# One VectorE instruction of 1024 tokens per field product, in place of two of 512

## What was changed

`multiply` issues one tensor_tensor over all 1024 tokens of a product, where it issued two over 512 each, and signals `prod_ready[k]` once for it. The four places that count `prod_ready` (SyncE's arrays, TensorE's reduction, ScalarE's copies of the transposes, and the product itself) use half the count; all of them waited for both halves before.

```diff
@@ build_arrays (SyncE) @@
-                        sp.wait_ge(prod_ready[LAST_USE[a]], 2 * (quarter - ROOMS[a] + 1))
+                        sp.wait_ge(prod_ready[LAST_USE[a]], quarter - ROOMS[a] + 1)
@@ hidden (TensorE) @@
-                pe.wait_ge(prod_ready[k], 2 * quarter + 2)
+                pe.wait_ge(prod_ready[k], quarter + 1)
@@ keep_transposes (ScalarE) @@
-                        act.wait_ge(prod_ready[LAST_USE[0]], 2 * (quarter - 1))
+                        act.wait_ge(prod_ready[LAST_USE[0]], quarter - 1)
@@ multiply (VectorE) @@
-                for g in range(2):
-                    lo, hi = g * GT, (g + 1) * GT
-                    nc.vector.tensor_tensor(prod[0:rows, quarter % 2, k, lo:hi], operands[0][:, lo:hi],
-                                            operands[1][:, lo:hi], ALU.mult).then_inc(prod_ready[k], 1)
+                nc.vector.tensor_tensor(prod[0:rows, quarter % 2, k, :], operands[0], operands[1], ALU.mult)\
+                  .then_inc(prod_ready[k], 1)
```

## The computation

```python
e = jnp.stack([tbl_0[ids[:, 0]], ..., tbl_38[ids[:, 38]]], axis=1)      # (1024, 39, 32)
conv1 = einsum('bid,bjd,ijk->bkd', e, e, W1)       # all pairs of fields, 128 outputs
hidden1, final1 = conv1[:, :64], conv1[:, 64:]
conv2 = einsum('bid,bjd,ijk->bkd', e, hidden1, W2)
z = sum over d of concatenate([final1, conv2], axis=1)
h = relu(concatenate([z, dense_ctx], 1) @ W_top1 + b_top1)
h = relu(h @ W_top2 + b_top2)
y = h @ W_top3                                     # (1024, 1)
```

## Where the time went without the edit

| | kernel before |
|---|---|
| profiled execution | 466.8 us, span 464.7 us |
| TensorE (PE), busy | 423.3 us (91%) |
| VectorE (DVE), busy | 368.3 us (79%), 617 instructions |
| ScalarE (ACT), busy | 261.4 us (56%) |
| GpSimd (POOL), busy | 292.0 us (63%), 272 instructions |
| products of VectorE (L920) | 448 instructions of 512 tokens, mean 683 to 693 ns, 290.0 us in all |
| mean granted TensorE clock | 0.974 of full speed |

### Its profile

How to read it: one execution, slowest core, us unless ns; L and a number is a source line. 1 busy time by engine, 2 the same in 40 slices (tenths; PEclk the granted TensorE clock), 3 DMA queues, 4 the chain that set the end, 5 groups by cost and what they waited for, 6 DMA issues and landing times.

```text
span 464.7 us, 12885 instructions
## 1 busy us (share of the span) xinstructions
PE 423.3 (91%) x5266; PEld 312.0 (67%) x5266; DVE 368.3 (79%) x617; ACT 261.4 (56%) x534; POOL 292.0 (63%) x272
## 2 busy tenths in 40 slices
PE   1765988998999999997999999999799899999997
PEld 1544455666777777767777677768677577778787
DVE  4997899999778959869677968897696977879431
ACT  3814046773666656652666647663566657663651
POOL 5777777788777788777777887778777730000000
PEclk9997799999999999997999999999899999999999
DMA  8943776665455655553355554666255554555000
GB/s 247 403 89 107 201 197 176 191 200 152 119 167 167 175 163 141 170 175 97 106 166 166 163 174 121 175 169 182 62 150 174 151 156 130 152 161 170 2 1 0
DMA packets 32633, 70.52 MB, mean 152 GB/s; under 512 B 10888, under 2 KB 16976, under 8 KB 32448
## 3 DMA queue, kind: packets, MB, share of 16 engines
q1 hardware_dynamic: 22864, 64.45, 44.7%
q0 software_dynamic: 8576, 4.41, 5.8%
q10 hardware_dynamic: 1136, 0.86, 0.7%
HBM read 13.44 MB, written 0.00 MB: 29 GB/s over the span
## 4 chain that ended last, share of the span: by engine, by line
POOL 55%; PE 21%; issue 17%; DMA 2%; DVE 2%; ACT 2%; SPq 1%; DVEq 0%
POOL x L380 55%; PE acc L444 8%; PE gram L461 4%; PE misc L472 3%; PE fresh L430 2%; DVE prod L920 1%; DMA arrays<-xt 1%; PE misc L503 1%; SPq L359 1%; PE misc L493 1%; PE misc L495 1%; PE misc L482 1%; DVE tok L889 1%; DMA ids<-in_ids 1%; ACT tok L630 1%
## 5 line engine op out<-in xcount | busy, mean ns | idle before, releaser
L380 POOL DMA_INDIRECT x<-in_tbl,ids x268 | 291.8, 1089 | 84.7 <-issue 81.4
L444 PE MATMUL acc<-prod,w_pair 117*32 117x256 f32 (+1 forms) x3584 | 205.6, 384 | 8.1 <-DVE prod L920 6.8
L444 PEld LDWEIGHTS acc<-prod,w_pair 117*32 117x32 f32 (+1 forms) x3584 | 112.9, 111 | 92.2 <-issue 14.9
L920 DVE TENSOR_TENSOR prod<-arrays 117x512 f32<-117x512 f32 x192 | 123.7, 683 | 20.6 <-DMA arrays<-xt 20.6
L920 DVE TENSOR_TENSOR prod<-xt,arrays 117x512 f32<-117x512 f32 x192 | 124.4, 687 | 12.3 <-DMA arrays<-xt 11.9
L461 PE MATMUL gram<-x_apart,tok 128*103 128x156 f32 x512 | 74.7, 299 | 0.1
L461 PEld LDWEIGHTS gram<-x_apart,tok 128*103 128x103 f32 x512 | 68.4, 170 | 3.3 <-issue 3.3
L670 ACT ACTIVATE m_sum<-gram 64x640 f32<-64x640 f32 (+1 forms) x62 | 42.3, 683 | 43.6 <-PE gram L461 38.5
L675 ACT ACTIVATE g_sum<-gram 32x384 f32<-32x384 f32 (+2 forms) x155 | 63.2, 408 | 1.8
L642 ACT ACTIVATE x_apart<-tok 32x312 f32<-32x312 f32 x128 | 60.0, 469 | 1.9
L653 ACT ACTIVATE xt<-fresh 117x512 f32<-117x512 f32 x64 | 34.8, 594 | 46.1 <-PE fresh L430 44.8
(11 more groups left out here) (76 smaller groups left out, 217.9 us busy)
## 6 DMA issues: line engine op xcount, KB each, us to landing
arrays<-xt SPq DMA_DIRECT2D x288, 156.0 KB
left<-xt SPq DMA_DIRECT2D x64, 156.0 KB
x<-in_tbl,ids POOLq DMA_INDIRECT x268, 2.4
prod<-in_head_tables SPq DMA_DIRECT2D x4, 512.0 KB, 7.7
prod<-in_head_ids SPq DMA_DIRECT2D x3, 512.0 KB, 8.4
w_layer<-in_w_layer SPq DMA_DIRECT2D x1, 1280.0 KB, 15.4
kept_ids<-in_kept_ids ACTq DMA_DIRECT2D x6, 128.0 KB
prod<-in_head_ids SPq DMA_DIRECT2D x2, 256.0 KB, 5.6
```

The costliest lines, as they stand in the source:

```text
L380: pool.indirect_dma_start(out=x[:, part % RING, i, :], out_offset=None, in_=ap[f"tbl_{f}"], in_offset=bass.IndirectOffsetOnAxis(ap=ids[:, ...
L444: last = nc.tensor.matmul(acc[s * D:(s + 1) * D, half * ACC:(half + 1) * ACC], w_pair[0:rows, k, half * HH:(half + 1) * HH], by_s[:, s, :, :],
L920: nc.vector.tensor_tensor(prod[0:rows, quarter % 2, k, lo:hi], operands[0][:, lo:hi], operands[1][:, lo:hi], ALU.mult).then_inc(prod_ready ...
```

## A guess before measuring

GpSimd's gathers were taken to set the pace until 376 us. Longer waits add 32 us to 465.6, shorter runs of products return about 3, TensorE's tail stays: 494 us, range 456 to 530.

## Measured

The edit cost 10.1% of the run time.

With one instruction of 1024 tokens per product the kernel took 510.94 us (median of 4 runs, 508.67 to 513.24), against 464.82 us for the kernel before in the same comparison: the ratio is 1.1014, with a 95% interval of 1.0915 to 1.1113. It is 46.1 us slower. All ratios are taken over runs in the faster of two states that executions show, each against the kernel before in the same comparison, so they can differ a little from the quotient of the medians given.

A forecast was written before the change was run, and what follows sets the result against it.

The forecast's parts named there:

- GpSimd's gathers, not VectorE, bound the kernel where the change acts: Until 376 us, GpSimd sets the pace: its gathers hold 55% of the chain that ended last, VectorE 2%.
- 16 us were forecast: VectorE's work over the kernel: the change saves it 16 us, nearly all off the path.
- a product would repeat every 1.13 us instead of 1.20: VectorE's products: about 0.07 us less each, so one instruction should repeat every 1.13 us, an estimate.
- the step between the engines: Products and gathers running in step, one each per 1.25 us; claimed to break because 1.24 us no longer fits.
- happens to match: Where both engines run in step: the products' 1.25 us was said to match the gather's 1.24 us by chance.
- some 120 gathers meeting products: Gathers arriving inside a product wait 0.57 us on average instead of 0.30; with some 120, this adds 32 us.
- Shorter runs of products give back about 3: Gathers beside back-to-back products: shorter runs of products were to return about 3 us.
- the work behind the last gather would stay: TensorE's tail after 376 us was claimed to stay.
- The way to the other side: Step holds or shorter runs release gathers sooner: 13 us off gathers' waits before 376 us, 453 us; faster by over 2%: 0.13.

## Looking back

### Why the prediction was right, and which term was mis-sized

The main cause of the 46.1 us: GpSimd's gathers, which set the pace until the last of them, wait for VectorE's product instructions, and with one long instruction per product more of them wait, and longer. The same 268 gathers were busy 291.8 us before and 340.4 us after, the last of them ended 48.5 us later (376.95 to 425.50 us), and the span behind it was 87.8 and 85.9 us. With the gathers of tiles 2 to 7 left out, the two forms of the product took 452.43 us each.

- That GpSimd's gathers, not VectorE, bound the kernel where the change acts, was right: their share of the chain grew from 55% to 64%, while VectorE worked 18.4 us less (16 us were forecast) and the kernel became slower. That the shorter work is off the path is what the two kernels without late gathers show: the same 452.43 us with VectorE busy 364.4 and 349.7 us.
- That a product would repeat every 1.13 us instead of 1.20 was right: starts in the kernel after lie at 201.25, 202.38 and 203.52 us.
- That the step between the engines, one gather to each product, would break was right. Before, products and gathers shared a period of 1.25 us in long stretches and a gather took 0.94 us; after, inside a run of products, a gather takes 1.96 us and begins every 2.26 us, two products. From the boundary at which a gather gets through to the start of the next gather it is 1.21 us, so with a product every 1.13 us the next one comes 0.07 us behind a boundary. That the 1.25 us of two halves "happens to match" a gather's 1.24 was not a good reading: without late gathers the two halves took 1.20 us, so beside gathers the products ran 0.05 us slower, at the gathers' pace. With a small turn (a transpose of 64 columns) behind each long instruction, products came every 1.26 us, most gathers inside a run took 0.95 us again, and the kernel took 493.46 us, 17 us less than without the turn although VectorE was busy 27.7 us more. As the turn adds both time and a boundary, it stays open which of them restores the step.
- The mis-sized term is "some 120 gathers meeting products", each with 0.57 us of wait instead of 0.30, 32 us in all. The gathers' busy time grew by 48.6 us. The term has the same gathers wait in both kernels, but before the change most gathers met their products in step and did not wait: only 52 took 1.0 us or more, against 113 after it. Of the 40 us above 0.94 us per gather before, 20 us lay in 8 gathers that took 2.1 us and over, and the other 44 waited 0.44 us each; after, 8 us lay in 3 such gathers, and 110 waited 0.73 us each. The mean over a random arrival was the wrong model as well: 43 of those 110 began just behind a product's start and waited nearly a whole product, 1.96 - 0.94 = 1.02 us. So the loss was 46.1 us where about 28 were forecast, and 511 us still lies in a range that was wide, 456 to 530.
- The prediction had the two prices in one term, and they are two. Cutting each product at 896 tokens instead of 512, with the same pace and the same work, kept gathers at 0.94 us inside the runs and still took 481.89 us, against 465.27 us for halves with the same single signal: a gather that meets the start of a run falls into the long piece and takes about 1.55 us. By the gathers' busy time in the kernel with the added turns, the regained step is worth 340.4 - 318.7 = 21.7 us of the 48.6, and 26.9 us are left with the long instruction; this split is rough and not shown, as the turns also add boundaries and lengthen the runs, and 11 gathers there took 2.1 us and over.
- "Shorter runs of products give back about 3" is not isolated by any run; the fall from 20 to 8 us in gathers of 2.1 us and over points the same way and is larger. That the work behind the last gather would stay was nearly right: 87.8 and 85.9 us, and 84.9 with two halves and one signal, so the small difference is not due to the merged instruction. The way to the other side, 453 us with the step unbroken, did not happen: with a product every 1.13 us gathers took 1.96 us.
- That the products' signals are half as many has no measurable part in it: two halves with one signal took 465.27 us, 0.9985 of the kernel before (0.9928 to 1.0042).

The Trainium skill, page "SBUF — State Buffer", section "SBUF: two separate sides", says that VectorE and GpSimd share a pair of ports, and that a VectorE operation with two inputs in SBUF and a GpSimd operation that reads SBUF exclude each other: the one that starts first has the pair for its whole instruction. The traces agree in part: a product has two inputs in SBUF, a gather takes its row numbers from `ids` in SBUF, and a gather that begins inside a product ends about 0.9 us behind the start of a later VectorE instruction (1.96 us beside 0.94). But some gathers wait over several instructions, as the one of 5.17 us in the kernel before. The runs show when gathers get through, not which port they wait for.

### What to carry to other kernels

An engine that is off the critical path can still set the pace of the one that is on it: look at how the duration of a single instruction on the critical engine varies with what its neighbour runs at that moment, not only at waits, since here the loss shows as busy time of GpSimd and not as a longer wait before its gathers (84.7 us idle in both kernels). Merging two instructions saved 18.4 us of VectorE and cost 46.1 us, because gathers that fell into the long instruction waited longer and products at 1.13 us lost their step with the gathers. An engine that is off the path gains nothing by shorter work of its own: without late gathers both forms took 452.43 us. So before merging, compare the new period with the neighbour's, here 1.13 us against 1.21 us from one boundary to the next gather.

### What the runs showed that was not expected

- Before, some gathers were held over several boundaries between halves: one took 5.17 us beside products that ran back to back. With the single instruction the gathers of 2.1 us and over fell from 8 to 3, and nearly all others got through at the next product's start. So a boundary between halves did not always let a gather through, and what decides it stays open.
- TensorE's mean granted clock fell from 0.974 to 0.937 of full speed in the kernel after, where it waits more for its data. Its busy time grew from 423.3 to 432.4 us with the same 5266 instructions. The lower clock lies ahead of the last gather (0.97 before, 0.92 after), where GpSimd and not TensorE sets the pace; behind it the clock was 1.00 in both, and that span, where TensorE is on the chain, did not grow. That the waiting lowered the clock fits this, but no run shows it by itself.
